# Reordering the first and last slots of a gated cross-attention block

**Profiler page.** The page is one execution under the profiler, slowest core; times in us unless marked ns, Lnnn a source line. Parts: engine busy times, 40 slices in busy tenths (PEclk is TensorE's granted clock), DMA queues, the critical chain, the costliest instruction groups (busy, mean ns, idle before and its releaser), DMA issues.

```text
span 445.7 us, 13339 instructions
## 1 busy us (share of the span) xinstructions
PE 439.2 (99%) x4454; PEld 404.1 (91%) x4454; DVE 349.4 (78%) x1637; ACT 323.6 (73%) x1260; POOL 209.6 (47%) x223
## 2 busy tenths in 40 slices
PE   8999999999999999999999999999999999999997
PEld 6889999999999999999999999999999988889897
DVE  4898787888878787889788888888988899745441
ACT  5788877777777777777778887877777777744531
POOL 3575554535453545363636455356555455412420
PEclk9999999999999999999999999999999999999999
DMA  7960000000000000000000000000000000001102
GB/s 232 397 270 2 3 2 1 0 0 0 0 0 0 0 0 1 1 1 2 2 2 1 1 3 1 2 2 2 1 3 2 2 2 2 1 0 49 47 25 73
DMA packets 4659, 12.71 MB, mean 29 GB/s; under 512 B 896, under 2 KB 1536, under 8 KB 4352
## 3 DMA queue, kind: packets, MB, share of 16 engines
q1 hardware_dynamic: 4032, 10.88, 6.4%
q10 hardware_dynamic: 576, 1.18, 0.8%
HBM read 9.96 MB, written 2.10 MB: 27 GB/s over the span
## 4 chain that ended last, share of the span: by engine, by line
PE 92%; DVE 4%; DMA 1%; ACT 1%; issue 1%; POOL 0%; SPq 0%; DVEq 0%; POOLq 0%
PE A L839 14%; PE O L874 13%; PE T L854 13%; PE O L886 13%; PE A L792 11%; PE A L794 10%; PE A L793 10%; PE T L1050 6%; DVE prob L525 2%; DMA prob<-in_L_xattn_Wk 1%; PE O L1019 1%; DVE v L498 0%; DVE qk L556 0%; ACT prob L376 0%; POOL Wk_lo L286 0%
## 5 line engine op out<-in xcount | busy, mean ns | idle before, releaser
L249 POOL TENSOR_TENSOR prob<-prob,invsum 128x512 f32<-128x512 f32 x128 | 133.5, 1046 | 178.1 <-DVE invsum L533 178.1
L376 ACT ACTIVATE prob<-prob,rowmin 128x128 f32<-128x128 f32 x512 | 198.4, 396 | 0.0
L525 DVE CUSTOM_DVE_ANT_0 prob<-A,bias,rstd 128x128 f32<-128x128 f32 x512 | 144.0, 348 | 20.2 <-PE A L839 19.7
L376 ACT ACTIVATION_READ_ACCUMULATOR prob<-prob,rowmin 128x1 f32 x512 | 100.3, 196 | 0.0
L385 ACT ACTIVATE probT<-T 128x512 f32<-128x512 f32 x64 | 37.7, 589 | 80.2 <-PE T L854 80.1
L854 PE MATMUL T<-ident,prob 128*128 128x128 f32 x512 | 68.8, 276 | 0.1
L839 PE MATMUL A<-qk 64*128 64x128 f32 x1024 | 66.2, 279 | 0.6 <-issue 0.3
L874 PEld LDWEIGHTS O<-probT,v 128*64 128x64 f32 x1024 | 55.3, 137 | 12.1 <-issue 12.1
L839 PEld LDWEIGHTS A<-qk 64*128 64x128 f32 x1024 | 59.9, 188 | 6.5 <-issue 5.6
L874 PE MATMUL O<-probT,v 128*64 128x128 f32 x1024 | 63.0, 276 | 0.4 <-DVE probT L539 0.4
L886 PE MATMUL O<-Wo_sb,headT 128*128 128x128 f32 x512 | 62.9, 275 | 0.0
(11 more groups left out here) (152 smaller groups left out, 705.4 us busy)
## 6 DMA issues: line engine op xcount, KB each, us to landing
XC<-in_xc SPq DMA_DIRECT2D x1, 3072.0 KB, 20.5
out<-X SPq DMA_DIRECT2D x7, 256.0 KB, 2.0
X<-in_x SPq DMA_DIRECT2D x1, 1664.0 KB, 13.5
XC<-in_xc SPq DMA_DIRECT2D x2, 256.0 KB, 6.0
XC<-in_xc SPq DMA_DIRECT2D x1, 512.0 KB, 9.5
Wo_sb<-in_L_xattn_Wo SPq DMA_DIRECT2D x1, 512.0 KB, 10.2
maskb<-in_mask_BxS_bf SPq DMA_DIRECT2D x1, 448.0 KB, 20.3
X<-in_x ACTq DMA_DIRECT2D x1, 384.0 KB, 6.7
```

The lines of the kernel that those rows point to most:

```text
L249: pool.tensor_tensor(pr, pr, invsum[:, c % 2, 4 * g:4 * g + 4].unsqueeze(2) .to_broadcast([P, 4, P]), ALU.mult).then_inc(prob_done, 1)
L376: e = act.activation(prob[:, c % 2, h, :], prob[:, c % 2, h, :], ACT.Exp, bias=rowmin[:, c % 2, h:h + 1], scale=-1.0, accum_out=rowsum[:, ...
L525: m = dve.tensor_tensor_reduce(prob[:, c % 2, h, :], A[g][:, n * P:n * P + P], bias[:, c % 2, :], rstd[:, k:k + 1], FMAX, ALU.add, ALU.min ...
```

**Old kernel.**

- median of 3 runs: 447.67 us (447.67 to 448.21)
- the profiled execution: its time: 447.54 us
- the profiled execution: its span: 445.7 us
- TensorE matmul busy (PE): 439.2 us, 99%
- TensorE weight load busy (PEld): 404.1 us, 91%
- VectorE busy (DVE): 349.4 us, 78%
- ScalarE busy (ACT): 323.6 us, 73%
- GpSimd busy (POOL): 209.6 us, 47%
- chain of work that ended last: PE 92%, DVE 4%, DMA 1%, ACT 1%, issue 1%

**Computes.**

```python
x = x + tanh(g_xattn[0]) * attention(layernorm(x), ctx, ctx, Wq, Wk, Wv, Wo, bo, mask)
x = x + tanh(g_ffn[0]) * ffn(layernorm(x), W_fc, b_fc, A_fc, B_fc, W_proj, b_proj, A_proj, B_proj)

# attention, for each batch and head (causal, with a padding mask):
dots = (q @ Wq) @ (k @ Wk).T * 64 ** -0.5       # masked entries: -max
out = softmax(dots) @ (v @ Wv);  out = concat(heads) @ Wo + bo

# ffn: each linear layer has 8-bit fake-quantised weights and a LoRA term of rank 16
linear(x) = x @ fake_quant(W).T + b + 2 * (x @ A.T) @ B.T
ffn(x) = linear_proj(gelu(linear_fc(x)))
```

**Patch.**

- First projections: for the fifth and sixth feature block the two matmuls that need no Wk_lo go ahead of the wait for it. ScalarE copies blocks 0, 1, 2 and VectorE block 3 (before: ScalarE 0 and 2, VectorE 1 and 3).
- Slot 0: both value projections go ahead of the second scores, into banks T0 and T1. VectorE copies the values first, takes the inverses between the mask steps and the copies of jobs 2 and 3 ahead of the bias; ScalarE takes the copies of jobs 0 and 1.
- Slot 1: the inverse of batch 0's third quarter moves in behind the first mask step, the inverse of batch 1's second quarter behind the statistics and the second value copy.
- Slots from 30 on (`soon`): VectorE takes the inverse first and the last turned copy ahead of the fourth mask step; one of the two value copies goes to ScalarE.
- Fillers: the quantising steps go to slots 18, 20, ... 28, the LoRA terms to 23 and 29, the group statistics to 19, 25, 32, the normalisation to 21, 27, 33, with GpSimd's and ScalarE's parts moved to fit.
- `rowmin` is declared at another place among the buffers.

```diff
@@ buffers and banks
+        rowmin = sb("rowmin", [P, 2, HEADS])
         W1_hi = sb("W1_hi", [P, FF], F32R)
...
-        rowmin = sb("rowmin", [P, 2, HEADS])
...
-        FIRST_V, CENTRED = (T0, O0), (A0, A1)
-        LORA, LORA_SLOTS = (O0[:, P:P + FF // 2], O1[:, 0:FF // 2]), (21, 28)
+        FIRST_V, CENTRED = (T0, T1), (A0, A1)
+        LORA, LORA_SLOTS = (O0[:, P:P + FF // 2], O1[:, 0:FF // 2]), (23, 29)
@@ GpSimd
-                if b in (24, 28, 31):
-                    group_rstd((24, 28, 31).index(b))
-                if b in (26, 30, 32):
-                    group_resid((26, 30, 32).index(b))
-                if b == 24:
+                if b in (20, 26, 32):
+                    group_rstd((20, 26, 32).index(b))
+                if b in (22, 28):
+                    group_resid((22, 28).index(b))
+                if b == 26:
                     weight_1_lo()
-                if b == 29:
+                if b == 30:
                     weight_2()
+            group_resid(2)
@@ ScalarE
-            def second_copy():
-                act.wait_ge(qk_done, FEATS + 1)
-                act.activation(qk[:, 1, 0], A0[:, :].rearrange("p (a t) -> p a t", a=2), ACT.Copy)\
-                    .then_inc(qk_out, 4)
+            def second_copies():
+                for j in range(2):
+                    act.wait_ge(qk_done, FEATS + j + 1)
+                    act.activation(qk[:, 1, j], A[j][:, :].rearrange("p (a t) -> p a t", a=2),
+                                   ACT.Copy).then_inc(qk_out, 2)
+
+            def last_values(i, c):
+                w = 2 * (c % 2)
+                act.wait_ge(v_done, 4 * (2 * i + c // 2) + w + 1)
+                act.activation(v[:, c // 2 % 2, w // 2, 0:512], A[LAST_JOBS.index(("v", 0))][:, :], ACT.Copy)\
+                    .then_inc(v_out, 1)
...
                 if first:
-                    second_copy()
+                    second_copies()
...
+                if there(i, c) and not pair_there(i, c, 1):
+                    last_values(i, c)
                 if there(i, c):
                     exps(i, c, 2)
...
-            first_copy(0).then_inc(qk_out, 2)
+            first_copy(0).then_inc(qk_out, 1)
+            first_copy(1).then_inc(qk_out, 1)
...
-            fillers = {22: weight_1_hi, 31: lambda: turned_hi(0), 32: lambda: turned_hi(1)}
+            fillers = {24: weight_1_hi, 31: lambda: turned_hi(0), 32: lambda: turned_hi(1)}
@@ VectorE
             def first_slot():
 
+                values_copy(0, 0, 0)
+                values_copy(0, 0, 1)
                 mask_max(0, 0, 2)
+                inverse(0, 0, 0)
                 mask_max(0, 0, 3)
-                batch_bias(0, 1)
-                inverse(0, 0, 0)
                 inverse(0, 0, 1)
-                second_copy(1)
                 second_copy(2)
                 second_copy(3)
-                values_copy(0, 0, 0)
-                values_copy(0, 0, 1)
-                inverse(0, 0, 2)
+                batch_bias(0, 1)
 
             def slot(i, c, filler=None, early=None):
...
+                soon = not pair_there(i, c, 1)
+                if soon and there(i, c - 1):
+
+                    inverse(i, c - 1, 3)
                 if there(i, c):
                     mask_max(i, c, 0)
-
-                soon = not pair_there(i, c, 1)
-                if (second or soon) and there(i, c - 1):
-                    inverse(i, c - 1, 3)
+                if second:
+                    inverse(0, 0, 2)
                 if there(i, c):
                     mask_max(i, c, 1)
                 if there(i, c - 1):
-                    if not (second or soon):
+                    if not soon:
                         inverse(i, c - 1, 3)
                     probT_copy(i, c - 1, 1)
                 if there(i, c):
                     mask_max(i, c, 2)
+                if there(i, c - 1) and soon:
+                    probT_copy(i, c - 1, 3)
+                if there(i, c):
                     mask_max(i, c, 3)
...
-                if there(i, c - 2) and pair_there(i, c, 1):
+                if there(i, c - 2):
                     add_y(i, c - 2)
-                if there(i, c - 1):
+                if there(i, c - 1) and not soon:
                     probT_copy(i, c - 1, 3)
-                if there(i, c - 2) and not pair_there(i, c, 1):
-                    add_y(i, c - 2)
                 if early:
                     early()
                 if there(i, c):
-                    values_copy(i, c, 0)
-                    if soon:
-                        values_copy(i, c, 1)
-                    inverse(i, c, 1)
+
+                    values_copy(i, c, 1 if soon else 0)
                 if second:
                     pair_stats(0, 1)
                     values_copy(0, 1, 1)
+                if there(i, c):
+                    inverse(i, c, 1)
                 if filler:
                     filler()
...
-            first_qk_copy(1)
             first_qk_copy(3)
...
-                if b in (18, 19, 20):
-                    quantise(0, b - 18)
-                if b in (22, 24, 26):
-                    quantise(1, (b - 22) // 2)
+                if b in (18, 20, 22):
+                    quantise(0, (b - 18) // 2)
+                if b in (24, 26, 28):
+                    quantise(1, (b - 24) // 2)
...
-                if b in (23, 27):
-                    c = (b - 23) // 4
+                if b in (19, 25, 32):
+                    c = (19, 25, 32).index(b)
                     dve.wait_ge(x_done, 4 * c + 4)
                     group_stats(c)
-                if b in (25, 29):
-                    group_norm((b - 25) // 4)
-                if b == 31:
-                    dve.wait_ge(x_done, 12)
-                    group_stats(2)
-                if b == 32:
-                    group_norm(2)
+                if b in (21, 27, 33):
+                    group_norm((21, 27, 33).index(b))
@@ TensorE
                     pe.wait_ge(qk_out, FEATS + 4)
-                    pe.wait_ge(qk1_dve, 1)
...
-                elif g == 0:
-
-                    pe.wait_ge(v_out, 1)
+                else:
+
+                    pe.wait_ge(v_out, g + 1)
...
-                    pe.wait_ge(qk1_dve, 3)
+                    pe.wait_ge(qk1_dve, 2)
...
+            pe.wait_ge(w_hi, 4)
+            for j in range(4, 6):
+                first_project(Wk_hi, Wk_lo, j, 2 * P, range(2))
             pe.wait_ge(wk_lo1, 1)
             for j in range(4, 6):
-                first_project(Wk_hi, Wk_lo, j, 2 * P)
+                first_project(Wk_hi, Wk_lo, j, 2 * P, range(2, 3))
             pe.wait_ge(qk_out, 4)
-            pe.wait_ge(qk0_dve, 2)
+            pe.wait_ge(qk0_dve, 1)
...
-            pe.wait_ge(wv_lo, 1)
-            project_v(0, 0, 0, FIRST_V[0])
+            for n in range(2):
+                pe.wait_ge(wv_lo, n + 1)
+                project_v(0, 0, n, FIRST_V[n])
             pe.wait_ge(qk_out, FEATS)
-            pe.wait_ge(qk0_dve, 3)
+            pe.wait_ge(qk0_dve, 2)
             scores(0, 0, range(4, FEATS))
-            pe.wait_ge(wv_lo, 2)
-            project_v(0, 0, 1, FIRST_V[1])
```

**Predicted.** TensorE, busy for 99% of the span, was taken to set the time, so only its waits could be gained or added. The terms -1.3 - 0.4 + 1.4 summed to -0.3 us, forecast 447.3 us, range 446.1 to 448.2.

**After the run.** The edit hardly moved the run time (+0.39%).

| | before | after |
|---|---|---|
| median | 447.67 us (446.88 to 448.26, 8 runs) | 449.46 us (448.77 to 449.95, 8 runs) |
| ratio, 95% interval | | 1.0039 (1.0027 to 1.0050) |
| profiled execution: time, span | 447.54 us, 445.7 us | 449.36 us, 447.2 us |

The account below looks back on a forecast made before the run.

Parts of the forecast that it names:

- the late normalisation: Third group's normalisation, moved from slot 32 to 33: TensorE must wait for the addition and four normalising steps, +1.4 us.
- "1.3 us" gained in the first slots: First projections and first slots: TensorE's waits of 0.4, 0.3, 0.3 and 0.3 us go, a gain of 1.3 us.
- The last slots: Last slots: the turned copy ahead of the fourth mask step removes TensorE's wait at the attention matmuls, -0.4 us.
- The weight steps: Weight steps moved between slots 18 and 30: they lie in VectorE's idle time, where TensorE waits for nothing, zero.
- The way to the slow side that was named: Later second scores wait for batch 0's mask steps; first slots gain only 0.2 us, new wait stays: 448.5 us; slower 0.11.

**Why the prediction was wrong.**

**Main cause of the slower time.** The change moves one step on VectorE, the normalisation of the third group of four batches for the feed-forward part, behind an addition that waits for TensorE's projection of batch 31, while TensorE wants the normalised group directly behind that projection. TensorE waits 1.41 us there. Moved alone, with all else as before, this made the kernel 1.75 us slower (449.95 us against 448.2 us), which is what the whole change lost (1.8 us); taken out of the changed kernel, by normalising ahead of the addition, it left 447.36 us, 0.15% under the kernel before. What else the change does cancels nearly out in the traces: slot 2 is 0.87 us longer and the long stretch behind it 0.15 us, the last slots are 0.77 us shorter and the tail 0.20 us. The prediction had the late normalisation and priced it at 1.4 us, from the addition and the four normalising steps. That was the right mechanism and a little too small: the stage is 1.60 us longer. From the start of the addition (395.16 us) to the end of the last normalising step (396.48 us) it is 1.32 us; the rest lies in the hand-overs from TensorE to VectorE and back.

The Trainium skill ("TensorE: Matmul & The Clock Gate", "Step-by-step: what each phase is for") says that matmuls stay in program order. The trace agrees: the 32 matmuls of the first down projection had their inputs from ScalarE by 390.6 us, and started only at 397.02 us, behind the waiting turn.

**The step that failed: "1.3 us" gained in the first slots.** The prediction added up TensorE's waits there (0.4 us for Wk_lo, 0.3 us ahead of the first scores, 0.3 us for a copy, 0.3 us for row minima) as if each would come off the end. What the traces show instead:

- Ahead of the first scores the step was right in kind: against ScalarE's start on the second half of Wk_hi the scores come about 0.3 us earlier (3.03 to 3.08 us in six kernels with the new first projections, 3.38 and 3.39 us in two with the old), and 0.6 us (2.79 us) in the profile of the changed kernel, where ScalarE waited 1.07 us for that half to land. The wait for Wk_lo is still in that profile, 0.56 us instead of 0.44 us; and the kernel with only the normalisation moved, whose first slots are the old ones, shows none. Of the nine profiles only the two in which ScalarE waited for Wk to land (0.41 and 1.07 us) have it, so it is not a fixed sum that an edit can take away.
- From the first scores to the first attention nothing came off: 18.70 us instead of 18.72. The wait for the copy is gone, but the value projection that hides it now lies ahead of the second scores, which start 4.72 us after the first ones instead of 4.43. Behind the scores its 0.8 us had cost almost nothing: from the second scores to those of batch 1 it is 4.72 us before, 4.62 us after, and 4.71 us with only the value projection put back. The kernel before shows no wait of TensorE in this stretch; with the projection gone from it, the last job waits for VectorE's row minima of batch 0 (0.18 us, new) instead. From the scores of batch 1 to the first attention it is 9.36 us instead of 9.57. Of the two waits for row minima of batch 1 that the prediction counted, one (0.15 us) is gone and one (0.18 us) stays.
- Then a new wait of 0.65 us for probabilities came in slot 2, and with it a stage longer by 0.87 us. The change puts batch 1's second inverse behind the statistics and a value copy, and the prediction did not follow that move: GpSimd's normalisations run in order, the second began 1.5 us later, and the fourth was late for TensorE. With the inverse alone put back the stage was 11.70 us, as before, and the kernel took 448.64 us.

With the edits of the first slots alone on the kernel before, the time rose by 0.23% (0.14 to 0.32; 449.00 us against 447.95 us), where the prediction had -1.3 us. The trace of that kernel also has a wait at the turn of the second group, longer by 0.34 us, which the changed kernel doesn't have. This step put the time outside the range: instead of -1.3 us, the first slots of the changed kernel gave 0.3 to 0.6 us at the head and lost 0.87 us in slot 2. Without that error of 1.6 to 1.9 us (an estimate from these numbers) the 449.46 us would be 447.6 to 447.9 us, inside the 446.1 to 448.2 us named. (The prediction's sum, -0.3 us, makes 447.4 us of the median of 447.67 us, and not 447.3.)

**The last slots: -0.4 us forecast, -0.77 us in the trace,** but not by the way named: that the time there fell at all is luck for the prediction. The 0.38 us wait for the turned copy became a wait of 0.40 us for the value copy that now runs on ScalarE behind exponentials. The gain came after it: 0.67 us of it lies between the last two attentions, where among others the 0.23 us wait ahead of the second group's turn is gone. No run takes the edits of the last slots alone, so which of them did it is not shown.

**The weight steps: zero forecast.** The 318 us between slots 3 and 29, most of them loop, are 0.15 us longer, so this was near enough.

**The way to the slow side that was named** (mask steps of batch 0 eat the gain of the first slots, and the new wait stays, 448.5 us) is near to what happened, and fell short above all by the wait in slot 2 and by time outside the span. The changed kernel spends about 2.1 us of its time outside the span, the kernel before 1.8 us (449.36 less 447.2, and 447.54 less 445.7); that is 0.3 us of the 1.8 us lost. The kernel with the first slots alone has about 2.0 us, that with the normalisation alone moved 1.8 us. What causes it was not found out.

The Trainium skill ("Perfetto Trace Analysis", "Optimization Strategy") advises to find the gaps on the most-contended engine and what blocks them. This case agrees for the two new waits, each of which came off whole once its blocker was moved (1.41 and 0.65 us, worth 1.69 and 0.77 us to the end); it doesn't for the gaps of the first slots, where the gap went and the time stayed (18.72 and 18.70 us).

**What to carry to other kernels.**

A step that waits for nobody must not be queued behind one that waits for the engine that wants its result: on an engine that works in order, list for each moved step what stands in front of it and whom that waits for, and put fillers ahead of a wait, where they are free (here 1.7 us). Waits on the busiest engine are not a sum of gains: find the chain through the other engines first (scores, masks, next scores), for work put ahead of that chain delays it, and work beside it costs little (the same value projection made the second scores 0.29 us later ahead of them, and the next scores 0.1 us later behind them). Follow a moved small step (an inverse of 0.17 us) to the slowest in-order consumer behind it.

**What was not expected.**

- The start-up differs between executions by more than the change is worth at the head: the second half of Wk_hi started between 7.52 and 8.91 us in the profiles of these kernels, and the first scores between 10.60 and 12.12 us. From the first scores on, the same order of work repeats to 0.1 us (18.70, 18.69 and 18.76 us to the first attention in three kernels with the changed order). A change of a few tenths of a microsecond is therefore read from such an anchor, and not from the span.
- The time outside the span is not the same for two programs of one kernel: 1.76 to 1.86 us in 48 runs of the kernel before, 1.98 to 2.19 us in those that keep all of the change but one or two places.
